# Re-ordering the opening of a two-layer conditional kernel: fp32 fold, expert sums through a DRAM scratch, column sums inside the first product, one load queue

**Profiler page.** The page is one execution under the profiler, slowest core; times in us unless marked ns, Lnnn a source line. Parts: engine busy times, 40 slices in busy tenths (PEclk is TensorE's granted clock), DMA queues, the critical chain, the costliest instruction groups (busy, mean ns, idle before and its releaser), DMA issues.

```text
span 473.5 us, 7131 instructions
## 1 busy us (share of the span) xinstructions
PE 455.8 (96%) x2015; PEld 279.0 (59%) x2031; DVE 358.2 (76%) x721; ACT 258.6 (55%) x468; POOL 23.7 (5%) x86
## 2 busy tenths in 40 slices
PE   4997999999999999999989999999999999999996
PEld 3464776766776766676654545555555555555553
DVE  4764588777668776666688888888888888988885
ACT  5455878887745775344544445434543554455451
POOL 4000000000000000000000000000000000000000
PEclk9879999999999999999999999999999999999999
DMA  7676449965555655645323343444334334433432
GB/s 238 203 288 214 113 136 237 283 167 148 131 133 145 149 152 155 128 130 151 80 49 64 86 94 78 92 94 102 78 87 101 93 76 94 105 80 78 105 87 85
DMA packets 104729, 60.49 MB, mean 128 GB/s; under 512 B 69107, under 2 KB 92915, under 8 KB 104580
## 3 DMA queue, kind: packets, MB, share of 16 engines
q1 hardware_dynamic: 102084, 51.79, 44.1%
q10 hardware_dynamic: 2624, 8.46, 5.1%
HBM read 28.01 MB, written 8.39 MB: 77 GB/s over the span
## 4 chain that ended last, share of the span: by engine, by line
PE 90%; DVE 4%; ACT 2%; issue 2%; DMA 1%; SPq 1%; ACTq 0%; DVEq 0%
PE ps L1036 28%; PE ps L962 19%; PE ps L993 15%; PE ps L1051 14%; PE ps L982 6%; PE ps L986 1%; DVE region L814 1%; PE ps L947 1%; PE ps L935 1%; PE ps L1007 1%; ACT region L576 1%; PE ps L999 1%; SPq L322 1%; DMA x_all<-in_cond_ops 1%; DVE gmax L817 1%
## 5 line engine op out<-in xcount | busy, mean ns | idle before, releaser
L1036 PE MATMUL ps<-up_q,zq_all 128*128 128x464 bf16 (+1 forms) x768 | 154.8, 357 | 3.0 <-DVE region L814 1.5
L1036 PEld LDWEIGHTS ps<-up_q,zq_all 128*128 (+1 forms) x768 | 86.8, 114 | 67.6 <-ACT region L514 1.8
L962 PE MATMUL ps<-weff,xr 128*128 128x512 f32 x384 | 101.7, 415 | 0.1
L576 ACT ACTIVATE region<-region,gst 128x1376 f32<-128x1376 f32 x31 | 44.8, 1446 | 94.2 <-DVE gst L829 94.2
L962 PEld LDWEIGHTS ps<-weff,xr 128*128 128x128 f32 x384 | 73.8, 193 | 25.7 <-issue 9.6
L1051 PE MATMUL ps<-down_q,region 128*128 128x512 bf16 (+1 forms) x336 | 78.0, 379 | 1.4 <-ACT region L600 0.5
L993 PE MATMUL ps<-x1s,toep 128*128 128x512 f32 x288 | 76.0, 408 | 2.7 <-DVE x1s L732 2.6
L814 DVE SCALAR_TENSOR_TENSOR region<-ps,rowdeq,region 128x464 f32<-128x464 f32 (+1 forms) x96 | 66.2, 689 | 2.4 <-ACT region L568 1.7
L568 ACT ACTIVATE region<-ps,rowdeq 128x464 f32<-128x464 f32 (+1 forms) x96 | 57.2, 634 | 17.7 <-PE ps L1036 16.3
L817 DVE TENSOR_REDUCE gmax<-region 128x1 f32<-128x464 f32 (+1 forms) x96 | 60.5, 631 | 3.3
L993 PEld LDWEIGHTS ps<-x1s,toep 128*128 128x128 f32 x288 | 51.8, 188 | 14.8 <-issue 2.7
(11 more groups left out here) (135 smaller groups left out, 330.8 us busy)
## 6 DMA issues: line engine op xcount, KB each, us to landing
region<-in_xT SPq DMA_DIRECT2D x32, 256.0 KB, 3.0
region<-in_x SPq DMA_DIRECT2D x32, 256.0 KB, 3.2
region<-x_all SPq DMA_DIRECT2D x128, 64.0 KB, 2.2
out<-x_all SPq DMA_DIRECT2D x56, 128.0 KB, 1.7
x_all<-in_fw ACTq DMA_DIRECT2D x4, 688.0 KB, 6.3
zq_all<-in_fw ACTq DMA_DIRECT2D x4, 688.0 KB, 6.3
x_all<-in_fw ACTq DMA_DIRECT2D x5, 512.0 KB, 4.8
x_all<-in_fT SPq DMA_DIRECT2D x4, 256.0 KB, 4.8
```

Of the source, the lines that this page charges most:

```text
L576: nc.scalar.activation(gmag, g[:, u, :], ACT.Copy, bias=MAGIC, scale=gst[:, u, 2:3]).then_inc(gmag_done, 1)
L962: last = mm(o, xr[s][xn][:, r, :], weff[wn][:, r, :], start=(r == 0 and n == 0), stop=(r == PH - 1 and n == 2))
L1036: last = mm(ps[:, bank + half, 0:width], zq_all[:, t, :, r], up_q[half][:, r, c0:c0 + width], start=(r == 0), stop=(r == PH - 1))
```

**Timings so far.**

- median of 3 runs: 474.53 us (472.75 to 476.08)
- profiled execution: its own time: 475.27 us
- its span: 473.5 us
- TensorE matmul busy: 455.8 us (96%)
- VectorE busy: 358.2 us (76%)
- ScalarE busy: 258.6 us (55%)
- mean granted TensorE clock: 0.989

**Reference program.**

```python
def L0(x, cond):                       # x is 128 x 32 x 512, cond 128 x 128
    h = gelu(cond @ W0 + b0); h = gelu(h @ W1 + b1)
    att = softmax(h @ W2 + b2)                             # 128 x 8
    agg_w = einsum('bk,koi->boi', att, weight)             # a 32 x 32 mix for each sample
    y = einsum('boi,bih->boh', agg_w, x) + (att @ bias_k)[:, :, None]
    w0, w1 = coefs0 * mask0, coefs1 * mask1                # 3 experts, ranks 32 and 8
    decoded = y @ enc0.T @ w0.T + y @ enc1.T @ w1.T        # for each expert
    return y @ W_base.T + b_base + 0.5 * inverse_real_fourier(decoded).sum(experts)

def L1(x, cond):
    z = conv1d(x, weight, taps=9, groups=4) + (cond @ c_weight.T)[:, :, None] + fside_S_0[None, :, None]
    h = silu(bitlinear(z, w1)) * bitlinear(z, w3)          # 512 -> 1376, int8-like rows, ternary weights
    return bitlinear(h, w2)

x = x + L0(x, cond)
x = x + L1(x, cond)
```

**Patch.**

- ScalarE runs one Gelu on a column of the identity ahead of its first real one; TensorE runs bf16 products on the identity (`keep_warm`), four ahead of the first real product, one after it and two after the logits.
- The fold is 4 fp32 products instead of 12 fp32r ones on split parts; `enc` and `g` are padded from 40 to 128 rows with zeros.
- The expert sums are computed with samples on the partitions (2 products with 512 columns instead of 8 with 128), copied to SBUF, written to a DRAM scratch and read back in the layout that the mix wants (4 DMAs); 16 strided copies are gone.
- The column sums of `weff` are taken inside the first `through_weff`, part by part, in PSUM bank 7.
- `through_weff` runs one tile further ahead of `mix` and `conv` than it did.
- `w1` and `w3` are loaded by SyncE's queue, each as one DMA, behind the first loads and the shuffle of tile 1; sums, means and rounding of `w1` and `w3` come one or two tiles later. The convolution taps come block-diagonal, in 4 DMAs instead of 16.

```diff
+        aggs = x1_all[:, 19:21, :].rearrange("p a n -> p (a n)")
+        aggd = nc.dram_tensor("aggd", (BATCH, CH * CH), FP32).ap()
...
-SUM_AT = (2, 6, 27)
-MEAN_AT = (3, 5, 17)
-ROUND_AT = (5, 9, 18)
+SUM_AT = (4, 8, 27)
+MEAN_AT = (4, 6, 17)
+ROUND_AT = (6, 10, 18)
...
@@ sync engine
             sp.dma_start(co_sb, cond_ops).then_inc(ld_cond, 16)
-            sp.dma_start(cr_sb, cond_rows).then_inc(ld_rows1, 16)
-            sp.dma_start(eo_sb, expert_ops).then_inc(ld_exp, 16)
             sp.dma_start(cf_sb, coefs).then_inc(ld_coef, 16)
             sp.dma_start(mk_sb, masks).then_inc(ld_coef, 16)
+            sp.dma_start(cr_sb, cond_rows).then_inc(ld_rows1, 16)
             for c in range(PH):
                 sp.dma_start(ft_sb[:, c, :], fT[:, c, :]).then_inc(ld_fold[c], 16)
+            sp.dma_start(eo_sb, expert_ops).then_inc(ld_exp, 16)
             sp.dma_start(enc_sb, enc).then_inc(ld_wb, 16)
             for t in range(2):
                 sp.dma_start(xt[:, t], xT[t]).then_inc(xt_loaded[t], 16)
             sp.dma_start(wb_sb, wbT).then_inc(ld_wb, 16)
...
             sp.wait_ge(zeroed, 1)
+            for r in range(PH):
+                sp.dma_start(toep_raw[r:P:PH, PH - 1 + r:PH - 1 + r + TAPS, :], convw).then_inc(ld_conv, 16)
+            sp.dma_start(xs[:, 0], x[0].rearrange("p r q -> p (r q)")).then_inc(x_loaded[0], 16)
+            sp.wait_ge(agg_ev, 2)
+            sp.dma_start(aggd, aggs).then_inc(agg_out, 16)
             sp.wait_ge(cb_done, 1)
             sp.wait_ge(rows_filled, 1)
...
+            load_rows(0, 0)
+            load_rows(1, 0)
+            load_rows(1, 1)
+            sp.wait_ge(agg_out, 16)
+            for j in range(TB):
+                sp.dma_start(mixc[CH * j:CH * j + CH, :, :],
+                             aggd.rearrange("(t j) (i o) -> j i t o", j=TB, o=CH)[j]).then_inc(ld_mixc, 16)
             sp.wait_ge(xr_low, 1)
             sp.dma_start(xt[:, 0], xT[2]).then_inc(xt_loaded[0], 16)
+            load_rows(2, 0)
+            load_rows(2, 1)
+            load_rows(2, 2)
+            sp.wait_ge(xr_low, 2)
+            sp.dma_start(xt[:, 1], xT[3]).then_inc(xt_loaded[1], 16)
+            sp.dma_start(xs[:, 1], x[1].rearrange("p r q -> p (r q)")).then_inc(x_loaded[1], 16)
+            sp.dma_start(stage[0], fw1.rearrange("q r n -> q (r n)")).then_inc(ld_w[0], 16)
...
                 sp.wait_ge(x1_done, t + 1)
                 for b in range(TB):
                     sp.dma_start(x1p[s][:, b, 1:Q + 1], x1_all[b * CH:(b + 1) * CH, t, :]).then_inc(shuffled[s], 16)
-                if t + 3 < TILES:
-                    sp.wait_ge(xr_low, t + 2)
-                    sp.dma_start(xt[:, 1 - s], xT[t + 3]).then_inc(xt_loaded[1 - s], 16)
+                if t + 4 < TILES:
+                    sp.wait_ge(xr_low, t + 3)
+                    sp.dma_start(xt[:, s], xT[t + 4]).then_inc(xt_loaded[s], 16)
+                if t == 1:
+                    sp.dma_start(stage[1], fw3.rearrange("q r n -> q (r n)")).then_inc(ld_w[1], 16)
...
@@ gpsimd
+            nc.gpsimd.memset(g_sb, 0.0)
...
-            pool.wait_ge(mix_ev, 16)
+            pool.wait_ge(ld_mixc, 16 * TB)
@@ scalar engine
+            act.wait_ge(consts, 1)
+            nc.scalar.activation(warm, ident[:, 0:1], ACT.Gelu)
...
-            for c in range(PH):
-                act.wait_ge(ld_fold[c], 16)
-                nc.scalar.copy(weff[0][:, c, :], ft_sb[:, c, :]).then_inc(fold_high, 1)
...
-            act.wait_ge(aggw_mm, 1)
-            for j in range(TB):
-                mix_copy(nc.scalar.copy, 2, j).then_inc(mix_ev, 1)
-            act.wait_ge(ld_wb, 32)
-            weight_load(0, 0)
+            for n in range(2):
+                act.wait_ge(aggw_mm, n + 1)
+                nc.scalar.copy(aggs[:, n * H:(n + 1) * H], ps[:, AGGW_BANK + n, :]).then_inc(agg_ev, 1)
...
@@ vector engine
+            x_low(0)
+            x_low(1)
+            dve.wait_ge(g_mm, 1)
+            dve.wait_ge(zeroed, 1)
+            V.tensor_copy(g_sb[0:RANK, :], ps[0:RANK, 7, :]).then_inc(g_ev, 1)
...
@@ tensor engine
+            def keep_warm(n):
+                block = ident[:].bitcast(BF16)[:, 0:P]
+                for _ in range(n):
+                    mm(ps[:, 2, :], block, block.rearrange("p (one c) -> p one c", one=1).to_broadcast([P, PH, P]),
+                       start=True, stop=True)
...
+            def fold(c):
+                pe.wait_ge(ld_fold[c], 16)
+                return mm(ps[0:RANK, 7, :], cfs[:, 0, c * RANK:(c + 1) * RANK], ft_sb[:, c, :], start=(c == 0), stop=(c == PH - 1))
...
-            for o4 in range(CH // 4):
-                last = mm(ps[:, AGGW_BANK + o4 // 4, (o4 % 4) * BATCH:(o4 % 4 + 1) * BATCH],
-                          kw_sb[:, o4 * P:(o4 + 1) * P], attT, start=True, stop=True)
-            last.then_inc(aggw_mm, 1)
+            for n in range(2):
+                mm(ps[:, AGGW_BANK + n, :], attT, kw_sb[:, n * H:(n + 1) * H], start=True, stop=True).then_inc(aggw_mm, 1)
...
+                    if t == 0:
+                        sum_weff(r)
                 last.then_inc(u_mm, 1)
...
             through_weff(0)
-            sum_weff()
             through_weff(1)
             mix(0)
+            through_weff(2)
             for t in range(2, TILES):
                 mix(t - 1)
-                through_weff(t)
+                if t + 1 < TILES:
+                    through_weff(t + 1)
```

More of the change, by code:

```diff
@@ L55 @@
 AGGW_BANK = 3
-COLSUM_BANK = 6
+COLSUM_BANK = 7
 WPARTS = (HK + 1) // 2
-SUM_AT = (2, 6, 27)
-MEAN_AT = (3, 5, 17)
-ROUND_AT = (5, 9, 18)
+SUM_AT = (4, 8, 27)
+MEAN_AT = (4, 6, 17)
+ROUND_AT = (6, 10, 18)
 ZSTAGE0 = 10
@@ L157, in build @@
         att = x1_all[:, 13, 312:320]
+        warm = x1_all[:, 13, 320:321]
         ones1 = x1_all[0:1, 13, 384:512]
+        aggs = x1_all[:, 19:21, :].rearrange("p a n -> p (a n)")
         cr_sb = x1_all[0:1, 17:19, :].rearrange("p a n -> p (a n)")[:, 0:COND_ROWS]
         bb_sb, fs_sb, b2_sb = cr_sb[:, 0:H], cr_sb[:, H:H + CH], cr_sb[:, H + CH:COND_ROWS]
-        enc_sb = x1_all[0:RANK, 14, :]
-        g_sb = x1_all[0:RANK, 11, :]
+        enc_sb = x1_all[:, 14, :]
+        g_sb = x1_all[:, 11, :]
         attT = x1_all[0:KATT, 16, 0:BATCH]
@@ L170, in build @@
         cbs = x1_all[:, 16, 448:496].bitcast(BF16).rearrange("p (k n) -> p k n", k=3)
-        cfsr = [part[:].rearrange("p b q -> p (b q)")[:, 0:PH * RANK] for part in x1s]
         toep_raw = zs.rearrange("p b q -> p (b q)")[:, 0:SLOTS * CH].rearrange("p (s c) -> p s c", s=SLOTS)
@@ L187, in build @@
         ld_fold = [sem(f"ld_fold{c}") for c in range(PH)]
-        fold_high, fold_low = sem("fold_high"), sem("fold_low")
-        cfs_high = sem("cfs_high")
         ld_wb = sem("ld_wb")
@@ L203, in build @@
         weff_sum, weff_high = sem("weff_sum"), sem("weff_high")
-        weff_mm, weff_low, mix_ev = sem("weff_mm"), sem("weff_low"), sem("mix_ev")
+        weff_mm, weff_low, agg_ev = sem("weff_mm"), sem("weff_low"), sem("agg_ev")
+        ld_mixc, agg_out = sem("ld_mixc"), sem("agg_out")
         rows_filled = sem("rows_filled")
@@ L252, in weight_parts @@
             return parts + [(HL, stage2[0:HL, (HK - 1) * H:HK * H], down_q[0:HL, HK - 1, :], H)]
[L254 to L259, removed]
         def up_bank(k, u, c):
@@ L281, in _, with load_rows @@
             sp.dma_start(wb_sb, wbT).then_inc(ld_wb, 16)
[L282 to L289, removed]
-            sp.wait_ge(zeroed, 1)
-            load_taps(0)
-            load_taps(1)
+            sp.wait_ge(zeroed, 1)
+            for r in range(PH):
[3 more added lines that the diff above has]
+            sp.dma_start(aggd, aggs).then_inc(agg_out, 16)
             sp.wait_ge(cb_done, 1)
             sp.wait_ge(rows_filled, 1)
-            for part, k in ((0, 0), (1, 0), (1, 1), (2, 0), (2, 1), (2, 2)):
+            def load_rows(part, k):
                 p0 = CH * part + k
                 sp.dma_start(rows[p0:p0 + 1, :].rearrange("p (b o) -> p b o", b=BATCH), cbs[:, k, :]).then_inc(ld_rows, 16)
-            load_taps(2)
-            load_taps(3)
+            load_rows(0, 0)
[5 more added lines that the diff above has]
+                             aggd.rearrange("(t j) (i o) -> j i t o", j=TB, o=CH)[j]).then_inc(ld_mixc, 16)
             sp.wait_ge(xr_low, 1)
             sp.dma_start(xt[:, 0], xT[2]).then_inc(xt_loaded[0], 16)
+            load_rows(2, 0)
[5 more added lines that the diff above has]
+            sp.dma_start(stage[0], fw1.rearrange("q r n -> q (r n)")).then_inc(ld_w[0], 16)
             def turn_z(t):
@@ L425, in _, with weight_load @@
         def _(act):
[L426 to L442, removed]
+            def weight_load(done):
+                act.wait_ge(w_free, done)
+                for k in range(0, HK - 1, 2):
+                    if min(PH, -(-(k + 2) * H // HID)) == done:
+                        act.dma_start(stage2[:, k * H:(k + 2) * H].rearrange("p (k n) -> p k n", n=H),
```

(113 more changed lines are left out.)

**Outcome.** About level: a run takes 0.33% less time than it did.

Over 20 executions each, the changed kernel took 472.81 us at the median and the kernel before 474.93 us; the ratio is 0.9967, 95% interval 0.9956 to 0.9978, so 1.0 to 2.1 us less (the medians differ by 2.1). The profiled execution took 472.63 us (before: 475.27) with a span of 470.6 us (before: 473.5). The forecast was 468.1 us, 6.4 less; the measured time lies 0.01 us above the upper end of its range, and the change is a quarter to a third of the one forecast.

What follows compares the result with a forecast made beforehand. Up to the first convolution a serial chain was taken to bound the kernel, after it a nearly always busy TensorE. A convolution 3.7 us earlier plus 2.72 us for one more u gave 6.4 us less: 468.1 us, range 463.5 to 472.8.

Steps and rivals of the forecast that it cites:

- the shorter opening: Ahead of the first convolution: the first mix starts near 28 us instead of 35.6.
- the first shuffle would queue behind `w1`: Before the first convolution: the first mix's shuffled result waits on one queue behind w1, 2.8 MB, at least 6.3 us.
- fold, expert sums and low-rank products: In the opening: these end at about 18 us instead of 24.2.
- the low-rank products: In the opening: four products that took 5.84 us at the lower clock take half, 2.9 us, at the upper level.
- the first two tiles' products: In the opening: the first u with its column sums ends at about 22 us, the second 2.7 us later.
- The trip through the DRAM scratch: Before the first mix: reading 4096 runs of 128 bytes takes 8 us over 16 engines, and the mix starts near 28.
- The first convolution: At the end of the opening: it starts near 40.5 us, 3.7 earlier than 44.22.
- the tile ahead: At the first convolution: one more u is already done, worth 2.72 us of the saving.
- one that might stay low from the thin operands of the opening: Slower case: clock stays low, scratch trip and loads each delay a shuffle some 6 us; convolution near 49 us, 477 us total.

**Why the prediction was wrong.**

The prediction said that the shorter opening would bring the first `mix` forward from 35.6 to 28 us, that the first shuffle would queue behind `w1` and put the first `conv` at 40.5 us, 3.7 earlier, and that this and one more tile of `through_weff` already done, 2.72 us, would both reach the end: 6.4 us.

1. *The opening.* The first `mix` was forecast near 28 us and starts at 28.09, but that agreement is partly luck, as two misses offset each other. TensorE was slower than forecast: fold, expert sums and low-rank products end at 19.4 us (24.2 before), not at 18, partly because the low-rank products, forecast at 2.9 us, take 3.63 at the full clock. The forecast had halved all of the 5.84 us of before, but the clock, 0.96 on the mean from 15 to 20 us and 0.50 from 20 us, fell at about 19.6 us by our estimate, when they had already run for 1.2 us; only the other 4.6 us halve, which makes 3.5. And the first two tiles' products end at 25.4 and 28.1 us, not at 22 and 24.7. The trip through the DRAM scratch was quicker: it was forecast to take 8 us and to decide when `mix` starts, but the operand from it was in use at 25.1 us, 5.7 us after the first read was issued, and the product of the second tile ended last. The clock did not fall in the opening of this execution, as it had from 20 to 30 us before. That is not certain either: in three of the six variants of the changed kernel that were run, the base weight came 1.2 to 1.7 us late, the clock fell to 0.50 there, and the low-rank products took 5.37 us.

2. *The first convolution.* Right in kind and slightly too late: forecast at 40.5 us, behind a shuffle held up by `w1`, it starts at 39.36, and the shuffle takes 5.97 us. With the tile ahead TensorE stands 44.22 - 39.36 + 2.72 = 7.6 us further at that moment than before. So 7.6 us were there, and the span kept 2.9. The two steps that follow are where the prediction failed.

3. *The main cause: what the late shuffle does to TensorE's clock was not in the sum.* The prediction counted the delay of the shuffle and left out, without a reason, that the products behind an idle stretch can be slower; that term stood at nothing and measured 2.8 us. TensorE idles 3.44 us up to 39.36 us, the granted clock goes from 1.00 to 0.50, the lower of its two levels (1.2 and 2.4 GHz), and the first `conv` and the `mix` after it take 4.21 and 1.71 us instead of 2.34 and 0.86. At the second `conv` the lead is 2.05 us instead of 4.86: 2.8 us gone. With that idle stretch filled by 14 products that nobody reads, and nothing else changed, the clock stayed at 1.00, `conv` and `mix` took 2.12 and 0.86 us, and the kernel took 471.09 us, 1.7 less by the medians; in the profiled execution the span was 2.0 us shorter in spite of a start 1.0 us later. The prediction named the clock, but only as one that might stay low from the thin operands of the opening.

4. *The second cause: the tile ahead was booked as time saved.* The prediction added 2.72 us for the tile that is multiplied ahead. That tile shifts TensorE's work to the front, into the wait for the shuffle. At the end of stage 1 it has no product left to run while VectorE finishes residual, maxima and step of the last tiles, and it waits 1.9 us there, which the kernel before does not. So by this count about 0.8 of the 2.72 us are left. With `through_weff` put back in its old place the kernel took 473.07 us (ratio to the kernel before 0.9969, where the whole change has 0.9967): its place matters by 0.4 us of span, less still than the 0.8.

5. *What stood behind the late shuffle.* The prediction had the shuffle behind `w1` because both are on one queue. Putting `w1` on ScalarE's queue left the shuffle at 5.65 us (5.97 with one queue), and cutting it into quarters there at 5.58; putting it behind the first shuffle made that one quick but held the x of tile 2 for 10.15 us and the shuffle of tile 2 for 6.92, and made the kernel slower than it was before the change, 476.14 us. What these runs leave is that 5.5 MB come in two bursts beside the first tiles, where the DMA share is 0.87 to 1.10 from 34 to 45 us. The Trainium skill, in "DMA: Bandwidth & Descriptors", section "Issuing engines are not separate DMA queues", says that DMAs started by different engines run on the same 16 DMA engines and interleave there; the two runs with `w1` on the other queue agree, with 5.65 and 5.58 us. With `w1` and `w3` in quarters, one behind each of the first eight shuffles, the shuffle took 2.13 us, the first `conv` started at 36.77 us, the clock stayed up, and the kernel took 469.95 us, ratio 0.9881 (0.9851 to 0.9912).

The account of the span: 7.5 us won ahead of the first `mix` and still there (7.6) at the first `conv`, with the idle stretch paid for by the tile ahead; 2.8 lost to the lower clock after it; 1.9 lost at the end of stage 1; 2.9 left. The medians and the ratio give 1.0 to 2.1 us. Part of the rest is the choice of executions: the profiled one of the kernel before took 0.34 us more than its median, that of the changed kernel 0.18 less. Where what is left goes is not settled.

Left open: why a shuffle of 64 KB pieces beside `w1` on another queue takes more than twice as long as with the loads spread (5.6 to 5.7 us where it was 2.13), however `w1` is cut, since other loads (x, xT) were under way in those runs too and were not taken away; and how much of the gain of spreading `w1` and `w3` would come from spreading `w1` alone.

**What to carry to other kernels.**

When an opening gets shorter, look at which bulk loads now fall beside the first small transfers of the main loop, and try to spread them over iterations; another queue, or a place one shuffle later, didn't help here. A wait of TensorE's should be priced with the slower products behind it, and if it can't be removed, a few products in it that nobody reads are worth trying: here they gave back 1.4 to 2.0 us. Work pulled forward on the limiting engine is a gain only if something can fill its place at the end of the stage: look at that stage's last iterations before booking it.

**What the runs showed of the hardware.**

- A granted clock of 0.50 followed an idle stretch of 3.44 us at 36 to 39 us and lasted about 6 us, with TensorE fully busy from 39.4 us on. The kernel before had an idle stretch of 2.33 us at 42 to 44 us and kept 1.00. With the stretch filled, 1.00 stayed.
- The length of the idle stretch alone does not say whether the clock falls. In the kernel whose wait was filled with products, TensorE had waited 1.7 us for the base weight in the opening, and the clock was 0.50 from 16 to 18 us. After a wait of 1.89 us at the end of stage 1 the clock was 0.50 from 228 to 230 us in the execution with the loads spread, and stayed at 1.00 in the changed kernel, whose wait was as long.
- Four reads of 128 KB from a DRAM scratch in runs of 128 bytes landed in a median of 3.6 us each, and their result was in use at 25.14 us, 5.7 us after the first was issued at 19.48; the estimate from the mean packet had been 8 us.
